# Four fused layers on one core: one routing pass, weights on another queue, later embedding, row matmul in FC2, stores on two semaphores

### Which function is being tuned?

```python
x = experts(x, itok_B_0_7)        # 8 experts: LN(gelu(x@Wi[e] + bi) @ Wo[e] + bo + x)
emb = silu(sin_emb(itok_B_34_63)) @ W_ada + b_ada          # scale and shift for each sample
x = attention_block(LN(x) * (1 + scale) + shift, mask, bias)   # 16 heads, then LN, FFN 256-1024-256
basis = gram_schmidt(U) @ gram_schmidt(V).T                # 32 columns each
x = x + strength(x, safety) * ((x @ basis) @ basis.T[:, :32] @ resp_w.T + resp_b + safety_bias)
x = LN(x + branch[itok_B_0_2](x))  # 3 small gelu MLPs, chosen by sample
```

### Which lines change?

- The two routing passes become one of double width; the experts' row numbers are packed four to a word.
- Constants and the first expert's weights are issued from ScalarE's queue; ScalarE casts them before the other set-up work. A first-expert weight is cast without waiting for the sine embedding.
- The second quad is loaded before the fill stores; the mask comes in 32 pieces, one with each piece of weights.
- Sine, embedding matmul and the embedding's store move to the end of the first stage; some POOL set-up goes there too.
- The Gram-Schmidt row matmul moves from the middle of FC1 into FC2, and the operations around it move with it.
- In the last stage VectorE no longer computes a negated mean and the variance plus epsilon (POOL adds epsilon); the output ring grows from 2 to 4 and stores alternate between two semaphores, with one padding store when their number is odd.

```diff
+        def sources(eng, g):
+            src_word = src_bytes[:, :].bitcast(I32)
+            word = eng.value_load(src_word[0:1, bass.ds(g, 1)])
+            return [nc.s_assert_within(eng.compute_val((word >> (8 * q)) & 255), 0, B - 1,
+                                       skip_runtime_bounds_check_because="each byte is a sample's number")
+                    for q in range(QS)]
...
-            sp.dma_start(cst[:, :], const).then_inc(s["const_in"], 16)
             sp.dma_start(idx[:, 0:1], inp["itok_B_0_7"].rearrange("(b o) -> b o", o=1)).then_inc(s["idx_in"], 16)
             sp.dma_start(idx[:, 1:2], inp["itok_B_0_2"].rearrange("(b o) -> b o", o=1)).then_inc(s["idx_in"], 16)
-            sp.dma_start(cols_in, inp["cols_packed"]).then_inc(s["idx_in"], 16)
-            sp.dma_start(tstep[:, :], inp["itok_B_34_63"].partition_broadcast(P)).then_inc(s["time_in"], 16)
-            sp.dma_start(stage[:, 0, :].rearrange("p (k n) -> p k n", k=KC),
-                         inp["L0_cond_Wi"][0].rearrange("(k p) n -> p k n", p=P)).then_inc(s["a_w_in"], 16)
+            sp.dma_start(tstep, inp["itok_B_34_63"].partition_broadcast(P)).then_inc(s["time_in"], 16)
+            sp.dma_start(cols_in, inp["cols_packed"]).then_inc(s["cols_here"], 16)
...
-            sp.dma_start(w_ada[:, :, :], inp["L1_cond_W_ada"].rearrange("(c p) n -> p c n", p=P)).then_inc(s["small_in"], 16)
-            sp.dma_start(b_ada, inp["L1_cond_b_ada"].partition_broadcast(P)).then_inc(s["small_in"], 16)
-            sp.dma_start(stage[:, 1, :].rearrange("p (k n) -> p k n", k=FC),
-                         inp["L0_cond_Wo"][0].rearrange("(k p) n -> p k n", p=P)).then_inc(s["a_w_in"], 16)
...
             def a_next(g):
-                src = slots(sp, src_i, 0, g * QS + QS, B - 1)
+                src = sources(sp, g + 1)
                 sp.wait_ge(s["a_xT"], g + 1)
                 sp.wait_ge(s["a_xb"], g + 1)
                 load_quad(sp, src, x_rows, s["a_x_in"])
...
             sp.wait_ge(s["route_ready"], 1)
-            load_quad(sp, slots(sp, src_i, 0, 0, B - 1), x_rows, s["a_x_in"])
+            load_quad(sp, sources(sp, 0), x_rows, s["a_x_in"])
             for n in range(len(EROWS)):
                 sp.dma_start(erows[:, n, :, :], inp["erows_packed"][n].partition_broadcast(P)).then_inc(s["rows_in"], 16)
             sp.dma_start(rows[:, :, :], inp["rows_packed"].partition_broadcast(P)).then_inc(s["rows_in"], 16)
-            for b2 in range(2):
-                sp.dma_start(mask8[b2 * S:(b2 + 1) * S, :, :],
-                             inp["mask_Bx1xSxS_bk0"].rearrange("(n b) o q k -> b q (n o) k", b=2)[b2])\
-                    .then_inc(s["mask_in"], 16)
-            sp.wait_ge(s["emb_done"], 1)
-            sp.dma_start(emb_dram, emb).then_inc(s["emb_out"], 16)
-            sp.wait_ge(s["route_ready"], 2)
-            ends = [sp.value_load(end_i[0:1, 1, c:c + 1], min_val=1, max_val=C_TILES) for c in range(CLS)]
-            for q in [n - 1 for n in ends] + [ends[-1] + j for j in range(3)]:
-                sp.dma_start(l2_out[bass.ds(q * QS, QS)].rearrange("(a b) s d -> (b s) a d", b=2),
-                             cst[:, 0:PAIRS * D].rearrange("p (a d) -> p a d", a=PAIRS)).then_inc(s["c_filled"], 16)
+            sp.dma_start(w_ada[:, :, :], inp["L1_cond_W_ada"].rearrange("(c p) n -> p c n", p=P)).then_inc(s["ada_w_in"], 16)
+            sp.dma_start(b_ada, inp["L1_cond_b_ada"].partition_broadcast(P)).then_inc(s["ada_w_in"], 16)
...
             def piece_in(g):
                 n = sp.value_load(piece_i[0:1, 0, bass.ds(g, 1)], min_val=0, max_val=NQ - 1)
                 sp.wait_ge(s["b_w_lo"], g)
                 sp.dma_start(piece, inp["wb"][:, bass.ds(n * PIECE, PIECE)]).then_inc(s["b_w_in"], 16)
+                sp.wait_ge(s["mask_in"], g * 32)
+                for b2 in range(2):
+                    sp.dma_start(mask8[b2 * S:(b2 + 1) * S, bass.ds(n * PAIRS, PAIRS), :],
+                                 inp["mask_Bx1xSxS_bk0"][bass.ds(n * QS, QS)].rearrange("(a b) o q k -> b q (a o) k", b=2)[b2])\
+                        .then_inc(s["mask_in"], 16)
...
             sp.wait_ge(s["route_ready"], 3)
+            a_next(0)
+            sp.wait_ge(s["wrap_ready"], 1)
             piece_in(0)
-            a_next(0)
+            fill_c()
...
+            sp.wait_ge(s["emb_done"], 1)
+            sp.dma_start(emb_dram, emb).then_inc(s["emb_out"], 16)
             a_store(n_a)
...
-            def c_store(j):
+            def c_store(j, sem_out):
                 dst_word = dst_bytes[:, :, :].rearrange("p g q -> p (g q)").bitcast(I32)
                 word = sp.value_load(dst_word[0:1, bass.ds(j, 1)])
                 dst = [nc.s_assert_within(sp.compute_val((word >> (8 * q)) & 255), 0, ROWS - 1,
                                           skip_runtime_bounds_check_because="each byte is a row of the output")
                        for q in range(QS)]
-                sp.wait_ge(s["c_out"], apart(sp, j * (16 * QS) + 3 * (16 * QS)))
                 sp.wait_ge(s["c_y"], j + 3)
                 sp.wait_ge(s["const_in"], 16)
-                store_quad(dst, ring(y_ring, (j + 1) % 2), out, s["c_out"])
+                store_quad(dst, ring(y_ring, (j + 1) % 4), out, sem_out)
...
-            with sp.Fori(0, n_c) as j:
-                c_store(j)
-            c_store(n_c)
+            n_two = sp.snap((n_c + 2) // 2)
+            with sp.Fori(0, n_two) as t:
+                t = nc.s_assert_within(t, 0, (C_TILES + 2) // 2 - 1,
+                                       skip_runtime_bounds_check_because="t is below half the number of stores")
+                c_store(t * 2, s["c_out_even"])
+                sp.wait_ge(s["c_out_odd"], apart(sp, t * (16 * QS) + 16 * QS))
+                sp.sem_inc(s["c_free"], 1)
+                c_store(t * 2 + 1, s["c_out_odd"])
+                sp.wait_ge(s["c_out_even"], apart(sp, t * (16 * QS) + 16 * QS))
+                sp.sem_inc(s["c_free"], 1)
...
             o_ps = bank(5, "p (a n) -> p a n", a=PAIRS)
-            route(1)
-            pe.wait_ge(s["route_ready"], 2)
             a_turn(0)
-            pe.wait_ge(s["setup_act"], 3)
-            for c in range(KC):
-                last = pe.matmul(bank(6), wrap[:, c, :], w_ada[:, c, :], start=(c == 0), stop=(c == KC - 1))
-            last.then_inc(s["setup_ps"], 1)
+            pe.wait_ge(s["route_ready"], 3)
...
-                        if f == 5:
-                            pe.wait_ge(s["gs_sel"], apart(pe, g + 1))
-                            pe.wait_ge(s["gs_low"], apart(pe, g + 1))
-                            pe.matmul(ps[0:2 * R, 6, 0:D], sel[:, :, :], uvt_h[:, :], start=True, stop=False)
-                            pe.matmul(ps[0:2 * R, 6, 0:D], sel[:, :, :], uvt_l[:, :], start=False, stop=True)\
-                                .then_inc(s["gs_row"], 1)
                     pe.wait_ge(s["a_res"], g + 1)
                     for c in range(FC):
                         if c % (FC // 2) == 0:
                         if c % 2 == 0:
                             pe.wait_ge(s["a_split"], g * (FC // 2) + c // 2 + 1)
                         last = tokens_out(o_ps, [hid_h, hid_l], wo, c, FC)
+                        if c == 1:
+                            pe.wait_ge(s["gs_sel"], apart(pe, g + 1))
+                            pe.wait_ge(s["gs_low"], apart(pe, g + 1))
+                            pe.matmul(ps[0:2 * R, 6, 0:D], sel[:, :, :], uvt_h[:, :], start=True, stop=False)
+                            pe.matmul(ps[0:2 * R, 6, 0:D], sel[:, :, :], uvt_l[:, :], start=False, stop=True)\
+                                .then_inc(s["gs_row"], 1)
                         if c == 3:
                             a_turn(g + 1)
                     last.then_inc(s["a_fc2"], 1)
...
+            pe.wait_ge(s["setup_act"], 3)
+            pe.wait_ge(s["ada_w_in"], 32)
+            for c in range(KC):
+                last = pe.matmul(bank(4), wrap[:, c, :], w_ada[:, c, :], start=(c == 0), stop=(c == KC - 1))
+            last.then_inc(s["setup_ps"], 1)
...
+            act.dma_start(cst[:, :], const).then_inc(s["const_in"], 16)
+            act.dma_start(stage[:, 0, :].rearrange("p (k n) -> p k n", k=KC),
+                          inp["L0_cond_Wi"][0].rearrange("(k p) n -> p k n", p=P)).then_inc(s["a_w_in"], 16)
+            act.dma_start(stage[:, 1, :].rearrange("p (k n) -> p k n", k=FC),
+                          inp["L0_cond_Wo"][0].rearrange("(k p) n -> p k n", p=P)).then_inc(s["a_wo_in"], 16)
+            def cast_weight(e, n, first):
+                act.wait_ge(s["a_w_in" if n < 2 else "a_wo_in"], e * 16 + 16)
+                if n == 2 and first is not None:
+                    act.wait_ge(s["a_fc2"], first)
+                hi, _, staged = w_piece(n)
+                act.activation(hi, staged, ACT.Copy).then_inc(s["a_w_hi" if n < 2 else "a_w_mid"], 1)
             act.wait_ge(s["setup_ps"], 1)
```

(182 more changed lines are left out.)

140 lines of the change are left out of this document (69 added, 71 removed).

### Where does the old version spend its time?

One profiled execution on the slowest core, in us unless ns is written; L12 is line 12 of the kernel. 1 busy time (PEld: TensorE's weight loads), 2 busy tenths in 40 slices (PEclk: granted clock), 3 DMA queues, 4 the chain that ended last, 5 costly groups with the idle time before them and its releaser, 6 DMA issues.

```text
span 1706.6 us, 48158 instructions
## 1 busy us (share of the span) xinstructions
PE 1548.4 (91%) x15349; PEld 1480.0 (87%) x15350; DVE 1217.4 (71%) x2689; ACT 977.6 (57%) x1891; POOL 911.8 (53%) x824
## 2 busy tenths in 40 slices
PE   4889989988994799999999999999999999688996
PEld 2889989988893799999999999999999998587895
DVE  5567767767775487878787878787878787378765
ACT  3456456455652456565666666666666666356664
POOL 5455555555554556565656565656565653055433
PEclk9999999999996799999999999999999999899998
DMA  8321221222113424343434343434344340034322
GB/s 239 118 86 52 93 87 50 94 92 93 44 49 87 89 51 92 64 90 65 88 67 87 67 87 68 85 69 84 71 82 73 80 76 17 26 103 112 93 63 66
DMA packets 239607, 136.43 MB, mean 80 GB/s; under 512 B 156223, under 2 KB 228185, under 8 KB 239065
## 3 DMA queue, kind: packets, MB, share of 16 engines
q1 hardware_dynamic: 225689, 125.44, 32.2%
q10 hardware_dynamic: 13888, 10.62, 2.4%
HBM read 107.16 MB, written 28.84 MB: 80 GB/s over the span
## 4 chain that ended last, share of the span: by engine, by line
PE 71%; DVE 9%; issue 6%; ACT 4%; POOL 3%; ACTq 2%; SPq 2%; DMA 2%; DVEq 1%; POOLq 0%
PE ps L356 20%; PE ps L358 18%; PE ps L357 18%; PE ps L766 5%; PE ps L627 4%; DVE ht_h L1567 3%; PE ps L740 2%; PE ps L754 2%; DVE ht_l L1340 1%; DVE stats L1353 1%; ACT ps L1180 1%; PE ps L820 1%; POOL rstd L1933 1%; ACTq L1191 1%; PE ps L813 1%
## 5 line engine op out<-in xcount | busy, mean ns | idle before, releaser
L1340 DVE TENSOR_TENSOR hid_l<-hid,hid_h 128x512 fp32r<-128x512 f32 x264 | 186.9, 711 | 149.4 <-ACT hid_h L1109 81.2
L356 PE MATMUL ps<-xh,wc_hi 128*128 128x256 f32 x720 | 214.3, 298 | 28.0 <-DVE xl L1340 16.2
L357 PE MATMUL ps<-xl,wc_hi 128*128 128x256 f32 x720 | 207.2, 288 | 0.0
L358 PE MATMUL ps<-xh,wc_lo 128*128 128x256 f32 x720 | 207.2, 288 | 0.0
L1737 POOL TENSOR_TENSOR rstd<-vare,minus_half 128x2 f32<-128x2 f32 x99 | 82.3, 831 | 233.3 <-DVE vare L1362 233.3
L1023 ACT ACTIVATE hid<-ps,cols 128x256 f32<-128x256 f32 x272 | 114.1, 471 | 155.4 <-PE ps L358 155.4
L356 PE MATMUL ps<-wc_hi,hid_h 128*128 128x256 f32 (+1 forms) x680 | 199.3, 293 | 2.1 <-DVE hid_l L1340 2.1
L357 PE MATMUL ps<-wc_lo,hid_h 128*128 128x256 f32 (+1 forms) x680 | 196.0, 288 | 0.0
L358 PE MATMUL ps<-wc_hi,hid_l 128*128 128x256 f32 (+1 forms) x680 | 195.6, 288 | 0.0
L1883 POOL TENSOR_TENSOR stage<-stage,amax 128x1024 f32<-128x1024 f32 x64 | 122.1, 1908 | 115.4 <-DVE amax L1529 115.4
L356 PEld LDWEIGHTS ps<-xh,wc_hi 128*128 128x128 f32 x720 | 140.9, 196 | 43.0 <-DVE xl L1340 21.1
(11 more groups left out here) (276 smaller groups left out, 5104.7 us busy)
## 6 DMA issues: line engine op xcount, KB each, us to landing
stage<-fside_Bx16xSxS SPq DMA_DIRECT2D x124, 256.0 KB, 5.1
ada<-emb_dram SPq DMA_DIRECT2D x124, 128.0 KB, 2.9
xin<-x SPq DMA_DIRECT2D x144, 64.0 KB, 2.1
l_out<-yout SPq DMA_DIRECT2D x35, 256.0 KB, 2.3
out<-stage SPq DMA_DIRECT2D x140, 64.0 KB, 2.0
shared<-l_out ACTq DMA_DIRECT2D x34, 256.0 KB, 2.8
stage<-L_cond_Wi SPq DMA_DIRECT2D x8, 1024.0 KB, 5.0
stage<-L_cond_Wo SPq DMA_DIRECT2D x8, 1024.0 KB, 7.5
```

The lines of the kernel that those rows point to most:

```text
L356: pe.matmul(o, lhs[0], rhs[0], start=first, stop=False)
L357: pe.matmul(o, lhs[0], rhs[1], start=False, stop=False)
L358: return pe.matmul(o, lhs[1], rhs[0], start=False, stop=last)
L1340: return dve.tensor_tensor(out_t, whole, high.bitcast(F32), ALU.subtract)
```

### How long did it take before?

| | |
|---|---|
| median of 3 runs | 1704.74 us (1702.23 to 1705.16) |
| profiled execution | 1708.45 us, its span 1706.6 us |
| PE, PEld, DVE, ACT, POOL busy | 91%, 87%, 71%, 57%, 53% |
| chain that ended last | PE 71%, DVE 9%, issue 6%, ACT 4%, POOL 3% |
| mean granted TensorE clock | 0.962 |

### Did it help?

About level: a run takes 0.39% more time than it did.

The changed kernel takes 1711.07 us (median of 5 runs, 1709.71 to 1712.17) against 1704.74 us (1702.23 to 1706.77): ratio 1.0039, 95% interval 1.0027 to 1.0051. It is slower, where 1664 us was forecast.

The account below looks back on a forecast made before the run. TensorE was taken to set the first stage's time, so only gaps at set-up and changes of expert and the last stage could give back: 1704.7 - 18 - 16 - 9 + 2 - 1 = 1663; forecast 1664 us, 1650 to 1682.

Parts of the forecast that it names:

- Set-up, forecast 18 us saved: Before the first tiles: FC1 starts near 22 instead of 31.5 us, second quad some 4 us late; about 18 us saved.
- Changes of expert, forecast 16 us saved: First stage: row matmul, moved to FC2, no longer waits 23.0 us for U and V's low part; 16 us counted.
- Between the stages, forecast 1 us saved: Late embedding adds steps between the stages, but row numbers come in one load instead of four; 1 us gained.
- Last stage, forecast 9 us saved, 2 lost to padding: VectorE loses two small operations per tile, POOL its store waits; 9 us saved, a padding store at the end costs 2.
- POOL's 25.3 us behind stores: Last stage: POOL's 25.3 us wait for stores, delaying ScalarE's scale, would vanish; part of the 9 us saved.
- The strongest way to a slower end that was named: FC2: Gram-Schmidt chain, begun later, ends after FC2; 2 us in each of 34 tiles, about 1746 us; slower overall 0.03.

Follow-up runs that it names:

- the six variants: Changed kernel with epsilon on VectorE 1702.38 us; one store semaphore 1709.24; fills spread 1702.69; row matmul in FC1 1718.87; first three together 1693.86; plus scale/shift on SyncE 1692.36.

### Why was the prediction wrong?

The changed kernel took 6.3 us more (1711.1 against 1704.7 us) where some 41 us less were forecast, because work taken off one wait was put in front of another. Two such places outweigh the loss, each shown alone: the addition of epsilon on POOL (with it back on VectorE the changed kernel took 1702.4 instead of 1711.1 us) and the seven fill stores ahead of the third quad's load (spread over the changes of expert, 1702.7 us). With both mended and the last stage's stores as before the change, 1693.9 us were measured, against 1707.5 us for the kernel before beside it. By the traces, from one point that both kernels pass to the next, set-up saved 2.7 us up to the fourth quad's turn and the changes of expert 12.1; between the stages 4.5 were lost, in the second stage 3.7 and in the last 9.1, with 0.7 gained between these two: a loss of 1.8 us in all.

**Set-up, forecast 18 us saved.** The earlier start was right in kind: FC1 began at 24.2 instead of 31.6 us (22 was forecast), and the second quad's turn came at 41.8 instead of 52.7. One step that failed was to follow SyncE's queue only to the second quad. It issues in order, and the fills (7.2 us on the queue with their row numbers) were moved behind that quad, which is ahead of the third. TensorE waited 7.8 us there and went on at a granted clock of 0.50 (1.2 GHz); by the fourth turn 2.7 us were left. With the fills spread, the third turn came at 55.5 instead of 62.3 us, against 66.6 before: 11 us. The other 7 of the 18 were not there either way. The forecast let the second quad go near 36 us and its turn be some 4 us late; its load was issued from 36.8 us on, but the four transfers took 2.4 us to issue and some 2 to land, and the turn came 17.6 us after the start of FC1, where about 9 were wanted.

**Changes of expert, forecast 16 us saved.** The first stage gained 14.8 - 2.7 = 12.1 us between its fourth and last turn. The mechanism was right: with the row matmul put back into FC1 the trace shows 10.8 of these 12.1 us lost again, and the kernel took 1718.9 us. The size was off because the chain on VectorE still ends in a wait, now for the first split: 16.7 us where 19.2 were spent on U and V. The forecast left 7 of 23.0 us in 8 places, about 0.9 at each; 2.4 were measured. Of the 12.1 us less waiting is only about 7 (for U and V or the split, and for weights: 30.5 us before, 23.6 after); the other 5 lie in TensorE's busy time (397.7 instead of 403.0 us), at a granted clock of 0.98 instead of 0.96. The forecast had no such term, so part of its nearness is luck.

**Between the stages, forecast 1 us saved.** It lost 14.8 - 10.3 = 4.5 us. Four loads of scale and shift had been issued early; after the move they stood in ScalarE's queue for 2.6 us on the chain that starts the second stage. Issued by SyncE they brought the start forward by 1.4 us. About 1.4 us of the loss lie ahead of the last store's landing, where the chain now passes two mask pieces (1.55 us of SyncE's queue); moving these was not tried.

**Second stage, not in the forecast.** It lost 10.3 - 6.6 = 3.7 us between its first turn and its last pooling, 2.9 of them in the last two poolings, where the granted clock fell to 0.50 (last section).

**Last stage, forecast 9 us saved, 2 lost to padding.** The step that failed counted two small operations as gone from VectorE and put nothing for the one that POOL took over. VectorE's load was not the limit. It was a cycle: statistics, inverse root on POOL, scale and a high part on ScalarE, the low part on VectorE, the next statistics. The addition left VectorE, where it took 0.16 us, and came into the same cycle on POOL, where it took 0.48 and one more hand-over. Short tiles went from 4.38 (4.57 in the second class) to 4.72 us; with the addition back on VectorE they took 4.31, and the last stage took 204.3 us from its first residual to the end instead of 213.6 (204.5 before). The Trainium skill's page "GPSIMD Engine Reference", section "3.1 Elementwise — side-by-side cycle accounting", says that an instruction on POOL passes two software dispatch steps where VectorE has one; the trace agrees with its direction, 484 against 161 ns for the same 128x2 addition (medians).

**The stores.** POOL's 25.3 us behind stores did vanish, but in the changed kernel this bought nothing while the addition set the period: the store scheme as before the change left the period at 4.72 us, and at 1709.2 us the kernel was not clearly faster than the changed one. Where the tiles are short again, the ring of four on two semaphores matters: 4.31 us in the second class with it, up to 4.61 without. The padding store cost about 4 us at the end, not 2.

**The strongest way to a slower end that was named** (the Gram-Schmidt chain delaying every tile of the first stage) did not happen: tiles there stayed 12.5 us apart. The slower end came by other ways.

Open is where 4.5 of the 6.3 us lie, since the traces differ by 1.8 only. The kernel before took 1702.2 to 1706.8 us beside the changed kernel and up to 1712.1 later, and its one profiled execution (1708.45 us) is not among the faster; no trace of a faster one was taken.

### What carries over to other kernels?

Before moving a small operation off a busy engine, find the cycle that sets the period: on another engine in the same cycle it costs its time there and a hand-over (here 1.07 instead of 0.69 us from the aggregation to the power). A queue that issues in order does not lose what is moved back in it; follow it to the next load that somebody waits for. And look at what a transfer's early issue was hiding before it is put where it is used.

### What was not expected of the hardware?

Late in the second stage the same work got another clock. Windows of 2 us of the same pause, before and then after (window, length, PE busy, PEld, DVE, ACT, POOL, granted clock, DMA share, GB/s):

```profile
1444.00:1446.00 2.00, 0.65 (x4) 0.42 (x4) 1.78 (x5) 0.79 (x2) 0.00 (x0) 1.00 0.00 0
1446.00:1448.00 2.00, 1.42 (x12) 1.42 (x12) 1.13 (x2) 0.32 (x1) 0.00 (x0) 1.00 0.00 0
1448.00:1450.00 2.00, 2.00 (x19) 1.84 (x18) 1.69 (x4) 1.35 (x2) 0.00 (x0) 1.00 0.00 0
```

```profile
1434.50:1436.50 2.00, 0.66 (x4) 0.42 (x4) 1.78 (x5) 0.75 (x2) 0.00 (x0) 1.00 0.00 0
1436.50:1438.50 2.00, 1.37 (x9) 1.37 (x10) 1.17 (x2) 0.37 (x1) 0.00 (x0) 0.84 0.00 0
1438.50:1440.50 2.00, 2.00 (x11) 1.76 (x11) 1.01 (x2) 0.47 (x2) 0.00 (x0) 0.50 0.00 0
```

TensorE pauses alike in both, but after the pause the granted clock fell to 0.50, the lower level of 1.2 GHz, in the changed kernel and not in the kernel before; 11 matmuls instead of 19 fitted into the next 2 us. It happened twice, at about 1438 and 1458 us, and the last two poolings of the stage came 23.56 and 15.59 us after the one ahead of them instead of 22.10 and 14.12: 2.9 us. The traces of the six variants show the first of these two intervals at 23.56 to 23.59 us too, so the kernel before is the exception; it has one trace, and whether the program or the execution decides is open.
